# Normalisation of the second token block on ScalarE, new places for the side work, and no constant matmuls at the start

## What was changed

- The second block's first normalisation moves from VectorE to ScalarE. ScalarE computes x * root + (-mean * root) as one activation, with a new small tile nmr: VectorE negates the means, GpSimd multiplies by the roots. XN's readers wait for a new semaphore, xn_act.
- The 11 matmuls of constants at the start are gone (WARM = 0, and FILL = 0 for a second place).
- The means of the `rows` and of Win (`centre win`) are taken off in the PROLOGUE and not behind dense step 0.
- GpSimd's order changes: load 0 comes ahead of the seeds, loads 2 and 3 (gate and up, units 6 to 13) move from step 0 to step 1, behind the second block's root, the seed 3 and the turn.
- SyncE issues its loads from the fifth staged one on, and the one of bc, only when load 0 has landed.
- The other numbers of the `..._AT` tables move, most of them by less than one or two dense steps.

```diff
--- before.py
+++ after.py
@@ -141,7 +141,7 @@
     place(XT_AT, [[("xt", 1, t)] for t in range(TPB)])
     place(XCOPY_AT, [[("xcopy", 1, t)] for t in range(TPB)])
     place(W1_AT, [[("cast", "W1", i)] for i in range(DEPTH * DFF // D)])
-    place(W2_AT, [[("rows",), ("centre", "win")], [("centre", "w2")]])
+    place(W2_AT, [[("centre", "w2")]])
     place(WOUT_AT, [[("cast", "Wout", 0)]])
     place(XBIAS_AT, [[("xbias", b)] for b in range(NBLK)])
     place(MASK_AT, [[("cast", "mask", k)] for k in range(KT)] + [[("maskones",)]])
@@ -161,7 +161,7 @@
         for kind, t, *f in steps:
             order += {"stats": [("stats", 0, 0, t), ("root", 0, 0, t, 1)], "norm": [("norm", 0, 0, t)],
                       "codes": [("cast", "gate", t), ("cast", "up", t)], "seed": [("seed", t)],
-                      "first": [("first", t, *f)], "load": [("load", t)], "grow": [("grow", t)]}.get(kind, [(kind, 0, t)])
+                      "first": [("first", t, *f)], "rows": [("rows",)], "centre": [("centre", "win")], "load": [("load", t)], "grow": [("grow", t)]}.get(kind, [(kind, 0, t)])
     order.append(("decay",))
     for step, rest in zip(dense, after):
         order.append(step)
@@ -170,40 +170,41 @@
     return order
 
 
-PROLOGUE = ((("seed", 0), ("stats", 0), ("stats", 1), ("norm", 0), ("seed", 1), ("norm", 1), ("stats", 2)),
-            (("xt", 0), ("codes", 0), ("load", 0), ("norm", 2), ("seed", 2), ("stats", 3), ("grow", 0)),
+PROLOGUE = ((("stats", 0), ("stats", 1), ("load", 0), ("norm", 0), ("seed", 0), ("stats", 2), ("norm", 1), ("seed", 1)),
+            (("xt", 0), ("codes", 0), ("norm", 2), ("seed", 2), ("stats", 3), ("grow", 0)),
             (("xt", 1), ("codes", 1), ("first", 0, 0), ("norm", 3), ("load", 1), ("grow", 1)),
-            (("xt", 2), ("first", 0, 1), ("xcopy", 0), ("first", 1, 0), ("grow", 2), ("grow", 3)),
-            (("xt", 3), ("first", 1, 1), ("xcopy", 1), ("first", 2, 0), ("first", 2, 1), ("xcopy", 2),
+            (("xt", 2), ("rows", 0), ("first", 0, 1), ("xcopy", 0), ("first", 1, 0), ("grow", 2), ("grow", 3)),
+            (("xt", 3), ("centre", 0), ("first", 1, 1), ("xcopy", 1), ("first", 2, 0), ("first", 2, 1), ("xcopy", 2),
              ("first", 3, 0), ("first", 3, 1), ("xcopy", 3)))
 EARLY_GROWTHS = 4
-WARM = 11
+WARM = 0
+FILL = 0
 ROOTN = 16
 GROWTHS = SEQ.bit_length() - 1
 LAG = 3
 CODE_LOADS = (("gate", 2, 6), ("up", 2, 6), ("gate", 6, 14), ("up", 6, 14), ("down", 0, 7), ("down", 7, 14))
 
 U1_AT = 85
-LOAD_AT = (0.2, 0, 7.1, 16.2)
-GROW_AT = (0, 0, 0.1, 0.5, 0.5, 0.5)
-LN_AT = (0.1, 1.1, 1.2, 1.4, 1.7, 4.1, 4.4, 5.0, 6.4)
-TABLE_AT = (5.3, 7.8, 8.1, 13.3)
-XT_AT = (4.5, 6.6, 8.9, 9.3)
-XCOPY_AT = (7.5, 8.0, 9.1, 9.9)
-W1_AT = (6.6, 8.8)
-W2_AT = (0.2, 8.9)
-WOUT_AT = (33.0,)
-XBIAS_AT = (12.8, 24.7)
-MASK_AT = (33.2, 38.1, 40.4, 41.8, 42.9)
-U1_CAST_AT = (45.4,)
-V1_AT = (47.0, 51.8, 56.6, 60.3, 65.9, 68.2)
-U2_AT = (71.5, 73.1, 75.0)
-CHAIN_AT = ((2.0, 5.6, 7.3, 8.8, 10.0, 11.4, 13.1, 13.6, 15 ... 77.7, 78.3, 78.6, 82.3, 82.9))
-WMASK_AT = (66.5, 72.9, 75.6, 77.1)
-W_AT = (82.6, 83.5, 85.8, 87.1)
-LN1_AT = ((75.9, 76.2, 76.7, 77.8, 77.8, 77.8, 78.4, 78.4, 78.6, 80.1, 80.9, 82.1, 82.6), (82.4, 86.5, 87.3, 90.1, 90.9, 91.8, 92.2, 93.6, 94.1, 95.4, 96.5, 97.2, 98.6))
-YBIAS_AT = ((102.3, 102.5, 104.7, 105.4), (110.8, 115.5, 122.1, 127.2))
-V2_AT = (88.3,)
+LOAD_AT = (1.8, 1.9, 15.7, 12.9)
+GROW_AT = (0, 0, 0, 0, 0.6, 0.8)
+LN_AT = (0, 0, 0, 0, 0.4, 2.2, 4.7, 6.7, 8.4)
+TABLE_AT = (5.1, 5.4, 6.1, 10.4)
+XT_AT = (4.3, 5.8, 8.0, 9.5)
+XCOPY_AT = (5.3, 7.4, 8.7, 10.0)
+W1_AT = (5.8, 7.4)
+W2_AT = (8.6,)
+WOUT_AT = (32.2,)
+XBIAS_AT = (22.6, 29.3)
+MASK_AT = (33.1, 37.8, 39.5, 41.3, 42.4)
+U1_CAST_AT = (45.3,)
+V1_AT = (48.1, 52.0, 56.9, 60.1, 65.6, 68.0)
+U2_AT = (73.0, 73.8, 75.3)
+CHAIN_AT = ((1.6, 5.3, 7.5, 7.5, 10.1, 11.4, 13.4, 14.2, 15 ... 76.1, 78.2, 78.7, 82.0, 82.5))
+WMASK_AT = (67.6, 69.3, 75.7, 75.9)
+W_AT = (82.3, 83.1, 85.4, 87.1)
+LN1_AT = ((76.0, 76.1, 76.1, 76.9, 76.9, 78.0, 78.4, 78.4, 78.4, 80.2, 81.0, 81.3, 82.1), (82.0, 86.3, 87.4, 90.0, 90.1, 91.6, 92.9, 93.4, 94.6, 95.5, 96.4, 97.7, 98.8))
+YBIAS_AT = ((99.7, 103.0, 104.8, 108.7), (111.4, 116.1, 128.2, 128.7))
+V2_AT = (88.4,)
 
 
 def place_psum(order):
@@ -320,6 +321,7 @@
         tmp = sb("tmp", [P, D])
         plow = sb("plow", [P, BT], F32R)
         st = sb("st", [P, TPB, 6])
+        nmr = sb("nmr", [P, 2, TPB])
         mv = sb("mv", [P, TPB, 2])
         sq = [sb(f"sq{b}", [P, TPB, DIM + 1]) for b in range(NBLK)]
         wsum = sb("wsum", [P, DEPTH * FH])
@@ -407,6 +409,7 @@
         wo_added = [sem(f"wo_added{b}") for b in range(NBLK)]
         act_used = sem("act_used")
         low_ready = [sem(f"low_ready{b}") for b in range(NBLK)]
+        xn_act, nmr_ready, neg_ready = sem("xn_act"), sem("nmr_ready"), sem("neg_ready")
         row_ready, ones_ready = sem("row_ready"), sem("ones_ready")
         win_centred, w2_centred = sem("win_centred"), sem("w2_centred")
         sq_ready = [sem(f"sq_ready{b}") for b in range(NBLK)]
@@ -533,6 +536,8 @@
             sp.dma_start(late[:], params2).then_inc(late_in, 16)
             for t in range(TPB, 2 * TPB):
                 sp.dma_start(X[:, t, :], x[t]).then_inc(x_in[t], 16)
+
+            sp.wait_ge(codes_in[0], 16)
             for n in range(FIRST_LOADS, NSTAGE):
                 load(n)
             sp.dma_start(bc[:], rows[0:2].partition_broadcast(P)).then_inc(bc_in, 16)
@@ -594,16 +599,23 @@
                     mm = pe.matmul(bank_of(key)[:, c], w, xl[b][:, k, c], start=False, stop=(k == KT - 1))
                 return mm
 
+            def constants():
+
+
+                pe.matmul(banks[0][:], onesr[:], onesr[:, 0:1].to_broadcast([P, D]), start=True, stop=True)
 
             pe.wait_ge(ones_ready, 1)
             for _ in range(WARM):
-                pe.matmul(banks[0][:], onesr[:], onesr[:, 0:1].to_broadcast([P, D]), start=True, stop=True)
+                constants()
             pe.wait_ge(prm_in, 16)
             for step in order:
                 kind = step[0]
                 if kind in ("xt", "yt"):
-                    layer = 0 if kind == "xt" else 1
-                    transpose_tile(step, xn_ready, (layer * NBLK + step[1]) * TPB + step[2] + 1)
+                    if step[0:2] == ("xt", 1):
+                        transpose_tile(step, xn_act, step[2] + 1)
+                    else:
+                        layer = 0 if kind == "xt" else 1
+                        transpose_tile(step, xn_ready, (layer + step[1]) * TPB + step[2] + 1)
                 elif kind == "win":
                     b = step[1]
                     pe.wait_ge(xt_copied, TPB * (b + 1))
@@ -664,6 +676,9 @@
                               stop=True).then_inc(full_of(step), 1)
                 elif kind == "first":
                     _, t, f = step
+                    if (t, f) == (0, 0):
+                        for _ in range(FILL):
+                            constants()
                     pe.wait_ge(xt_lo, t + 1)
                     for kind in ("gate", "up"):
                         wait_codes(pe, kind, f)
@@ -770,7 +785,13 @@
             squared = [0] * NBLK
             for step in order:
                 kind = step[0]
-                if kind == "xt":
+                if kind == "norm" and step[1:3] == (0, 1):
+                    t = step[3]
+                    act.wait_ge(nmr_ready, 1)
+                    wait_full(act, ("xt", 0, t))
+                    act.activation(XN[:, t, :], X[:, TPB + t, :], ACT.Identity, bias=nmr[:, 1, t:t + 1],
+                                   scale=root[NBLK][:, t:t + 1]).then_inc(xn_act, 1)
+                elif kind == "xt":
                     _, b, t = step
                     wait_full(act, step)
                     src = bank_of(step)[:].rearrange("p (k n) -> p k n", k=KT)
@@ -886,11 +907,15 @@
                     emit(dve.bn_aggr(mv[:, t, :], st[:, t, :]))
                 elif kind == "root":
                     t, n = step[3:]
+                    if step[1:3] == (0, 1):
+                        emit(dve.tensor_scalar(nmr[:, 0, :], mv[:, :, 0], -1.0, None, ALU.mult), neg_ready, hold=False)
                     emit(dve.tensor_scalar(var[NBLK][:, t:t + n], mv[:, t:t + n, 1], EPS, None, ALU.add),
                          var_ready[NBLK])
                 elif kind == "norm":
                     _, layer, b, t = step
                     n = b * TPB + t
+                    if (layer, b) == (0, 1):
+                        continue
 
                     dve.wait_ge(root_ready[NBLK], t + 1 if (layer, b) == (0, 0) else
                                 TPB + layer * NBLK + b)
@@ -1138,7 +1163,13 @@
                                    source[what][first:end].rearrange("f p d -> p f d")).then_inc(
                                        codes_in[step[1]], 16)
                 elif kind == "root":
+                    if step[1:3] == (1, 0):
+                        pool.wait_ge(xn_act, TPB)
```

(29 more changed lines are left out.)

## The computation

```python
x = L0_attn_x                                   # (4, 256, 512)
xn = _layernorm(x)                              # (x - m) / sqrt(v + eps)
x = x + _L0_attn_ref(xn, ...) + _L0_ffn_ref(xn, ...)
xn = _layernorm(x)
x = x + _L1_attn_ref(xn, ...) + _L1_ffn_ref(xn, ...)

# _L0_attn_ref: project 512 -> 64 (Win), four small layers of
#   layernorm, silu, a scan along the 256 tokens, layernorm, 64 -> 256 -> 64; then 64 -> 512
# _L0_ffn_ref:  hidden = silu(xn @ gate_w.T) * (xn @ up_w.T)   # 512 -> 1792, weights -1, 0, 1 times a scale
#               out = hidden @ down_w.T                        # 1792 -> 512
# _L1_attn_ref: xn @ (weight with 32 x 32 blocks masked).T + bias
# _L1_ffn_ref:  low rank: P = xn @ U1; H = P @ V1 + b1; Z = (silu(gate) * up) @ U2; out = Z @ V2 + b2
```

## Baseline

| what | value |
|---|---|
| time, median of 3 runs | 305.38 us (305.12 to 306.18) |
| the profiled execution | 305.49 us, span 303.6 us |
| TensorE (PE) | 291.7 us busy, 96% of the span |
| VectorE (DVE) | 175.8 us, 58% |
| GpSimd (POOL) | 159.2 us, 52% |
| ScalarE (ACT) | 118.4 us, 39% |
| mean granted TensorE clock | 0.977 of full speed |
| chain of work that ended last | PE 85%, POOL 6%, DVE 4%, issue 2%, DMA 1%, ACT 1% |

### Its profile

One profiled execution on the slowest core, in us unless ns is written; L12 is line 12 of the kernel. 1 busy time (PEld: TensorE's weight loads), 2 busy tenths in 40 slices (PEclk: granted clock), 3 DMA queues, 4 the chain that ended last, 5 costly groups with the idle time before them and its releaser, 6 DMA issues.

```text
span 303.6 us, 4378 instructions
## 1 busy us (share of the span) xinstructions
PE 291.7 (96%) x1573; PEld 194.3 (64%) x1573; DVE 175.8 (58%) x270; ACT 118.4 (39%) x197; POOL 159.2 (52%) x184
## 2 busy tenths in 40 slices
PE   6888989999999999999999999989999999999995
PEld 4785547665565657556565655646577888788784
DVE  3784796565725784684545745678887622333303
ACT  1552345453634132444635535223045730146500
POOL 4878259995391311155474284630467585047650
PEclk9795899999999999999999999999999999999999
DMA  7999618108000212010110011210020000200003
GB/s 256 328 286 208 101 35 124 33 1 121 2 0 2 69 36 71 0 35 13 37 35 26 2 35 38 69 35 2 0 69 1 3 1 32 73 35 0 0 2 138
DMA packets 11749, 17.86 MB, mean 59 GB/s; under 512 B 848, under 2 KB 6224, under 8 KB 11728
## 3 DMA queue, kind: packets, MB, share of 16 engines
q1 hardware_dynamic: 6624, 12.49, 12.7%
q0 software_dynamic: 4960, 4.98, 10.1%
q10 hardware_dynamic: 144, 0.12, 0.1%
HBM read 20.46 MB, written 2.10 MB: 74 GB/s over the span
## 4 chain that ended last, share of the span: by engine, by line
PE 85%; POOL 6%; DVE 4%; issue 2%; DMA 1%; ACT 1%; DVEq 0%; POOLq 0%
PE bank L593 15%; PE bank L594 15%; PE bank L690 15%; PE bank L561 8%; PE bank L563 8%; PE bank L562 8%; PE bank L652 5%; PE bank L624 3%; PE bank L630 2%; PE bank L555 2%; DMA early<-in_params 1%; PE bank L643 1%; PE bank L642 1%; PE bank L615 1%; POOL root L1079 1%
## 5 line engine op out<-in xcount | busy, mean ns | idle before, releaser
L1162 POOL TENSOR_TENSOR hidl<-hid,hidh 128x512 f16<-128x512 f32 x28 | 33.3, 1189 | 47.8 <-ACT hidh L756 47.6
L593 PE MATMUL bank<-xh,gatew 128*128 128x512 f16 (+1 forms) x136 | 45.5, 353 | 2.6 <-ACT XT L785 1.4
L594 PE MATMUL bank<-xl,gatew 128*128 128x512 f16 (+1 forms) x136 | 45.4, 353 | 0.0
L593 PE MATMUL bank<-xh,upw 128*128 128x512 f16 (+1 forms) x136 | 44.8, 348 | 0.0
L594 PE MATMUL bank<-xl,upw 128*128 128x512 f16 (+1 forms) x136 | 44.8, 348 | 0.0
L690 PE MATMUL bank<-downw,hidh 128*128 128x512 f16 x112 | 42.5, 380 | 0.0
L690 PE MATMUL bank<-downw,hidl 128*128 128x512 f16 x112 | 42.4, 379 | 0.0
L1168 POOL TENSOR_TENSOR actl<-hid,acth 128x512 fp32r<-128x512 f32 (+1 forms) x22 | 28.7, 1307 | 25.9 <-ACT acth L763 25.7
L1079 POOL TENSOR_TENSOR root<-var,powers 128x4 f32<-128x4 f32 (+1 forms) x25 | 23.6, 949 | 23.5 <-DVE var L942 19.9
L830 ACT ACTIVATE silu<-bank,early 128x512 f32<-128x512 f32 x28 | 19.2, 687 | 41.1 <-PE bank L594 41.1
L1011 DVE SCALAR_TENSOR_TENSOR hid<-bank,early,silu 128x512 f32<-128x512 f32 x28 | 21.0, 751 | 19.8 <-PE bank L594 19.3
(11 more groups left out here) (158 smaller groups left out, 607.1 us busy)
## 6 DMA issues: line engine op xcount, KB each, us to landing
X<-in_x SPq DMA_DIRECT2D x8, 256.0 KB, 5.6
out_x<-X SPq DMA_DIRECT2D x8, 256.0 KB, 2.0
downw<-in_down POOLq DMA_DIRECT2D x2, 896.0 KB, 8.3
stage<-in_v SPq DMA_DIRECT2D x6, 256.0 KB, 2.6
stage<-in_mask SPq DMA_DIRECT2D x4, 256.0 KB, 7.0
upw<-in_up POOLq DMA_DIRECT2D x1, 1024.0 KB, 11.9
gatew<-in_gate POOLq DMA_DIRECT2D x1, 1024.0 KB, 12.5
stage<-in_weight SPq DMA_DIRECT2D x4, 256.0 KB, 2.6
```

The lines of the kernel that those rows point to most:

```text
L593: pe.matmul(bank_of(key)[:, c], w, xh[b][:, k, c], start=(k == 0), stop=False)
L594: mm = pe.matmul(bank_of(key)[:, c], w, xl[b][:, k, c], start=False, stop=(k == KT - 1))
L1162: pool.tensor_tensor(hidl[:, n % FT, :], hid[:, n % UNITS, :], hidh[:, n % FT, :], ALU.subtract).then_inc(hid_lo, 1)
```

## Forecast, written ahead of the run

TensorE, without a gap from about 40 us, was taken as the bound, so gains come only before that. Terms: 4.1 + 2.1 - 1.4 = 4.8 us, 305.4 - 4.8 = 300.6 us; range 297.5 to 304.8 us.

## Measured

Faster: a run takes 1.7% less time than it did.

The kernel after takes 300.26 us (median of 4 runs, 299.97 to 300.54) against 305.44 us before; the ratio is 0.9827, with a 95% interval of 0.9806 to 0.9848. The forecast was 300.6 us. The profiled execution's span is 298.6 us, where it was 303.6 us.

The account below looks back on a forecast made before the run.

Parts of the forecast that it names:

- GpSimd's root: Second block's root on GpSimd, at 28.44 us before: expected 4 to 5 us sooner, with the work ahead put behind it.
- Three waits of TensorE: TensorE before 60 us: waits for centred Win 1.2 us, second block's first tile 1.5 us, XT's copy 1.4 us.
- the term of 4.1 us: TensorE before 60 us: waits for centred Win, second block's first tile and XT's copy, together 4.1 us, counted as gain.
- A full clock from 25 to 30 us: TensorE works 4.15 us at half clock there; about 2.1 us would come back at full speed.
- The cold start: At the start, without the constants, TensorE starts cold; charged 1 us against the gain.
- later roots of the first block: Second and third roots, later behind load 0 and the seed; charged 0.4 us against the gain.
- without VectorE's queue: Second block's first normalisation: ScalarE does it without VectorE's queue; two small new steps for nmr cost a few tenths.

## Looking back

### Why the prediction was right

The forecast was 300.6 us and the kernel takes 300.26 us, 5.2 us less than before. The main cause: two changes of order that keep TensorE fed, and so its clock at full, from 18 to 32 us, namely Win's means taken off in the prologue and GpSimd's root of the second block ahead of the loads, the seed and the turn. These two alone, in the kernel before, gave 301.7 us, 4.3 us less than the kernel before on the same chip. Neither does it alone: the early root gave 304.4 us (1.3 us less), the early means 307.0 us (1 us more than before).

- GpSimd's root was to come 4 to 5 us sooner, because two loads, the seed, the turn and a subtraction went behind it. It ran at 23.70 us and not at 28.44 us, 4.74 us sooner. With the root alone put back late, the kernel after took 307.7 us, and TensorE stood 6.9 us before the second block's first tile. Right.
- Three waits of TensorE, for the centred Win (1.2 us), the second block's first tile (1.5 us) and the copy of XT (1.4 us), were to go. The first and third went. For the second block's tiles 1.1 us of waiting remains, and a new wait of 0.8 us came, for the first scan's output. So the term of 4.1 us measured 2.2 us.
- A full clock from 25 to 30 us was to give back 2.1 us. It gave about twice that: the win matmuls took 3.68 us and not 4.87, the eight matmuls of gate 2 took 1.89 us and not 3.61, and the transposes and the up matmuls of unit 2 behind them about 1.3 us less, 4.2 us in all. In the kernel before the clock was at half from 23.1 to 33.3 us, and the forecast counted only the stretch from 25 to 30 us. The two sizes were wrong by about 2 us each, in opposite directions; the mechanism was right, but that the sum came within 0.4 us of the measured time is in part luck.
- The cold start was charged 1 us, later roots of the first block 0.4 us. The prologue's last matmul began 0.65 us later (19.95 against 19.30 us). With the constants put back win began 0.34 us sooner, the matmuls on the scan's output 0.11 us sooner, and the kernel took 300.41 us: nothing of the missing constants reaches the end, since the waits behind take it up.
- The terms were added up as if each stood by itself. They do not: with Win's means early and the root late, the 1.2 us of the gap and what the full clock had saved by then came back as one wait of 5.3 us, in which the clock fell to half. Gap, clock and root are one chain, and only closing the gap and bringing the root forward together gave the gain.
- ScalarE was given no term of its own: it was only to normalise "without VectorE's queue". With the new places it was needed in both orders that were tried: put back on VectorE, the normalisation made the kernel 307.1 us, because the fourth tile stood behind the first scan (41.84 us and not 36.45), and with that tile moved ahead of the scan the scan was late instead and the kernel took 305.2 us. VectorE is 1.9 to 2.0 us busy of every 2 there. So, as far as was tried, ScalarE is the condition for the new places. What makes the last 1.4 us (301.7 to 300.3 us) was not separated. The traces say where they lie: with the two changes of order alone TensorE still waits 1.5 us at 34.3 us for a result of the sub-network and 1.4 us at 36.3 us for the copy of XT, and neither wait is in the kernel after. Which of the moved places removes them was not tested, nor was SyncE's wait for load 0 by itself. ScalarE at the old places, on top of the two changes of order, gave 300.2, 300.5, 303.9 and 303.9 us; in one of the slower executions it normalised the first tile only at 27.51 us, behind the silu of gate 2, and TensorE waited 2.1 us.

### What to carry to other kernels

A gap of TensorE ahead of small matmuls can cost more in clock than in waiting (here 1.2 us of waiting and about 4 us of clock): look at the granted clock of the stretch behind it, not only at the length of the wait. But a wait closed alone can open a longer one at the next missing input, so follow the chain to the next releaser and move both. Where an engine is busy 1.9 us of every 2, moving one job ahead delays the one it passes (the wait went from the fourth tile to the scan); here the same job on another engine cured it.

### What the runs showed of the hardware

The clock row is not to be trusted before its first change. In the kernel after it reads 1.00 from the start to 285 us, but TensorE's timeline shows otherwise; the 128-column matmuls start 0.11 us apart at 10 us and 0.06 us apart at 14.3 us:

```profile
10.06 0.31 PE L598 MATMUL bank<-xh,gatew 128*128 128x128 f16 x1
10.17 0.31 PE L599 MATMUL bank<-xl,gatew 128*128 128x128 f16 x1
```

```profile
14.31 0.22 PE L598 MATMUL bank<-xh,gatew 128*128 128x128 f16 x1
14.37 0.22 PE L599 MATMUL bank<-xl,gatew 128*128 128x128 f16 x1
```

So TensorE ran at its lower level of 1.2 GHz up to 14.2 us, and the page's mean of 0.998 hides it; the count of matmuls in 2 us (19 and 40) tells it too. The Trainium skill, "TensorE: Matmul & The Clock Gate", section "Wait — 56ns, not 53.3ns?", gives 106.7 ns from start to start for 128 columns at 1.2 GHz and 55.6 ns at 2.4 GHz; the trace agrees, with about 0.107 and 0.056 us.

In the kernel before the clock fell at about 23.1 us, after a gap of only 1.15 us followed by the win matmuls of 64 columns; the same matmuls right behind dense work, as in the kernel after, did not lower it. The gap is the difference that the runs tie to it: with the root alone early the gap stayed (0.9 us) and the clock fell during win, and with Win's means early as well the gap went and the clock stayed full. A wait of 1.4 us at 38.7 us in the kernel before, followed by gate matmuls of 512 columns, did not lower the clock; one of 2.1 us ahead of matmuls of that kind, with both changes of order and ScalarE at the old places, was followed by half clock from 30 to 32 us.

Eleven constant matmuls at the start did not secure the full clock for the first tokens. From 10 to 12 us TensorE was at half clock in five of the six traces of kernels that have them (0.50 in the kernel before, and in the kernel after with the constants put back), and at half in the kernel after, which has none. The sixth trace, of the kernel with only the root early, was at full clock: 32 matmuls in these 2 us, and not 18, and 128-column matmuls 0.056 us apart from 9.5 us on.

```profile
10.00:12.00 2.00, 1.93 (x32) 1.75 (x30) 1.79 (x5) 1.88 (x4) 1.64 (x6) 1.00 0.82 322
```

So the state of the clock at the first tokens differs from trace to trace; whether the constants made the difference in the sixth is not shown.
